# Six gather slots, three sample buffers and first corners two pairs ahead in a deformable convolution with a mixture of experts

## What was changed

There are six slots instead of nine, so a slot comes round every three pairs. `work` keeps its size; the first half of its seventh slot becomes a third buffer for a pair's samples. ScalarE makes the first corners of pair m + 2 in its turn m, where it made those of pair m + 1; it waits for the transposition of pair m - 3 instead of m - 2 before it writes a buffer. At the start the waits that guard the reused parts of `work` move from GpSimd to ScalarE.

```diff
-SLOTS = KK
+SLOTS = 6
+BUFS = 3
...
-        work = sb("work", [P, SLOTS, 4 * C])
+        work = sb("work", [P, KK, 4 * C])
...
+        third = work[:, 6, 0:2 * C].rearrange("p (q c) -> p q c", q=2)
+        def samples(m, q):
+            return third[:, q, :] if m % BUFS == 2 else samp[:, m % BUFS, q, :]
...
                     if first and n == 7:
                         pool.wait_ge(a_t2, G)
-                        pool.wait_ge(a_set, G)
...
-                    act.wait_ge(s_gath[n % SLOTS], 16 * (TILES * i + n // SLOTS + 1))
-                    if q == 0 and not (first and m < 2):
-                        act.wait_ge(s_sT, PAIRS * i + m - 1)
-                    ins = act.activation(samp[:, m % 2, q, :], work[:, n % SLOTS, 0:C], ACT.Copy,
+                    act.wait_ge(s_gath[n % SLOTS], 16 * (TAPS // SLOTS * i + n // SLOTS + 1))
+                    if q == 0 and not (first and m < BUFS):
+                        act.wait_ge(s_sT, PAIRS * i + m - BUFS + 1)
+                    ins = act.activation(samples(m, q), work[:, n % SLOTS, 0:C], ACT.Copy,
                                          scale=set_sb[h][:, at:at + 1])
...
                         if first and m == 0:
-                            pass
-                        elif m + 1 < PAIRS:
-                            first_corner(i, m + 1, first)
+                            act.wait_ge(a_xn, G)
+                        if m + 2 < PAIRS:
+                            first_corner(i, m + 2, first)
                         elif next_:
-                            first_corner(i + 1, 0, False)
+                            first_corner(i + 1, m + 2 - PAIRS, False)
...
-                    dve.scalar_tensor_tensor(samp[:, m % 2, q, :], work[:, n % SLOTS, c * C:(c + 1) * C],
-                                             set_sb[n // HALF][:, at:at + 1], samp[:, m % 2, q, :],
+                    dve.scalar_tensor_tensor(samples(m, q), work[:, n % SLOTS, c * C:(c + 1) * C],
+                                             set_sb[n // HALF][:, at:at + 1], samples(m, q),
                                              ALU.mult, ALU.add).then_inc(s_acc, 1)
...
-                turn(m % 2, [samp[:, m % 2, q, k * P:(k + 1) * P] for q in range(2) for k in range(CC)]).then_inc(s_sT, 1)
+                turn(m % 2, [samples(m, q)[:, k * P:(k + 1) * P] for q in range(2) for k in range(CC)]).then_inc(s_sT, 1)
```

## The computation

```python
x = x + _L0_conv_ref(_ln_c(x), conv_weight, conv_bias, offset_w, offset_b)
t = _to_tokens(x)
t = t + _L0_ffn_ref(_ln_t(t), router_w, w1, b1, w2, b2)
x = _from_tokens(t, x)

# _L0_conv_ref, the samples and their convolution
for dy, dx in ((0, 0), (0, 1), (1, 0), (1, 1)):
    ...
    idx = clip(yi, 0, H - 1) * W + clip(xi, 0, W - 1)
    vals = vmap(gather_one)(xf, idx)
    sampled = sampled + vals * (w * valid)[:, None]
out = einsum('bckhw,ock->bohw', sampled, weight.reshape(O, C, KK))

# _L0_ffn_ref
for e in range(8):
    h = gelu(tokens @ w1[e] + b1[e], approximate=False)
    y = h @ w2[e] + b2[e]
    out = out + combine[:, e:e + 1] * y
```

## Where the time went without the edit

| what | before |
|---|---|
| time, median of 3 (us) | 3113.14 |
| the profiled execution's own time (us) | 3114.25 |
| its span in the trace (us) | 3112.4 |
| granted TensorE clock, mean share of full speed | 0.991 |
| PE, DVE, ACT, POOL busy (share of span) | 97%, 89%, 68%, 50% |
| chain that ended last: PE, DVE, issue, ACT, DMA | 77%, 11%, 6%, 2%, 1% |
| gathers (L402): count, bytes, share of the 16 DMA engines | 1152, 604 MB, 60.2% |
| first corner L484, one 128x256 (ns, median) | 512 |
| corner addition L804, one, 128x256 (ns, mean; two in a row take 0.88 us) | 480 |
| high part L584 / low part on DVE L810 (ns, mean) | 597 / 686 |
| Gelus L542 and L545 / hidden low part L822 (ns, mean) | 684 and 690 / 690 |
| expert addition L833, one of two (ns, mean; two in a row take 0.78 us) | 480 |
| start to start of L1088 in full pairs, in the chain near 1540 us (us) | 4.68, 4.69, 4.69 |

### One profiled run, no edit

One profiled execution on the slowest core, in us unless ns is written; L12 is line 12 of the kernel. 1 busy time (PEld: TensorE's weight loads), 2 busy tenths in 40 slices (PEclk: granted clock), 3 DMA queues, 4 the chain that ended last, 5 costly groups with the idle time before them and its releaser, 6 DMA issues.

```text
span 3112.4 us, 73586 instructions
## 1 busy us (share of the span) xinstructions
PE 3012.7 (97%) x22895; PEld 2802.7 (90%) x22895; DVE 2760.4 (89%) x7815; ACT 2105.2 (68%) x3897; POOL 1549.7 (50%) x1166
## 2 busy tenths in 40 slices
PE   6897899999999999999999999999999999999998
PEld 6896799999999999999999999999999999999997
DVE  5787899999999999999999999999999999999984
ACT  5565666766776766766677676676677676667664
POOL 0003655555555555555555555555555555555540
PEclk9898999999999999999999999999999999999999
DMA  8887777777777777777777777777777777767750
GB/s 242 249 241 236 284 229 223 229 236 233 232 232 231 226 234 229 224 232 238 230 232 231 230 226 235 226 225 234 237 230 230 230 229 232 232 222 228 237 162 14
DMA packets 247929, 702.94 MB, mean 226 GB/s; under 512 B 41387, under 2 KB 74947, under 8 KB 247499
## 3 DMA queue, kind: packets, MB, share of 16 engines
q0 software_dynamic: 165888, 604.05, 60.2%
q1 hardware_dynamic: 81995, 98.33, 10.5%
HBM read 647.41 MB, written 54.87 MB: 226 GB/s over the span
## 4 chain that ended last, share of the span: by engine, by line
PE 77%; DVE 11%; issue 6%; SPq 3%; ACT 2%; DMA 1%; DVEq 0%; POOL 0%; ACTq 0%; POOLq 0%
PE ps L1073 22%; PE ps L1088 20%; PE ps L1104 18%; PE ps L1045 9%; DVE samp L804 5%; DVE moe L833 3%; PE ps L1145 2%; SPq L305 2%; PE ps L1000 1%; DVE h_lo L822 1%; PE ps L1157 1%; DVE sT_lo L810 1%; PE ps L1058 1%; PE ps L1014 1%; ACT moe L498 1%
## 5 line engine op out<-in xcount | busy, mean ns | idle before, releaser
L402 POOL DMA_INDIRECT work<-table,set_a x576 | 737.0, 1280 | 895.1 <-DVE samp L804 527.8
L402 POOL DMA_INDIRECT work<-table,set_b x576 | 810.3, 1407 | 564.2 <-DVE samp L804 436.5
L1073 PE MATMUL ps<-cw,sT_hi 128*128 128x256 f32 x4608 | 873.5, 286 | 14.9 <-ACT sT_lo L503 14.9
L584 ACT ACTIVATE sT_hi<-ps 128x512 fp32r<-128x512 f32 x576 | 343.8, 597 | 737.3 <-PE ps L1045 737.1
L1073 PEld LDWEIGHTS ps<-cw,sT_hi 128*128 128x128 f32 x4608 | 743.6, 190 | 57.2 <-ACT sT_lo L503 18.6
L1088 PE MATMUL ps<-tnT_hi,big 128*128 128x512 f32 x2048 | 767.6, 415 | 1.8 <-ACT moe L545 1.8
L1104 PE MATMUL ps<-big,h_hi 128*128 128x256 f32 x4096 | 746.6, 280 | 6.0 <-DVE moe L833 5.9
L804 DVE SCALAR_TENSOR_TENSOR samp<-work,set_a,samp 128x256 f32<-128x256 f32 x1728 | 720.3, 481 | 12.9 <-ACT samp L484 9.6
L804 DVE SCALAR_TENSOR_TENSOR samp<-work,set_b,samp 128x256 f32<-128x256 f32 x1728 | 718.3, 479 | 10.5 <-ACT samp L484 9.2
L1073 PE MATMUL ps<-cw,sT_lo 128*128 128x256 f32 x2304 | 654.2, 284 | 0.0
L1104 PEld LDWEIGHTS ps<-big,h_hi 128*128 128x128 f32 x4096 | 633.8, 188 | 13.1 <-issue 5.4
(11 more groups left out here) (134 smaller groups left out, 3267.0 us busy)
## 6 DMA issues: line engine op xcount, KB each, us to landing
table<-work SPq DMA_DIRECT2D x128, 256.0 KB, 4.3
work<-in_x SPq DMA_DIRECT2D x32, 512.0 KB, 5.3
xc<-in_x SPq DMA_DIRECT2D x32, 512.0 KB, 4.5
out<-moe SPq DMA_DIRECT2D x64, 256.0 KB, 2.8
work<-table,set_a POOLq DMA_INDIRECT x576, 5.3
work<-table,set_b POOLq DMA_INDIRECT x576, 5.9
moe<-in_w SPq DMA_DIRECT2D x2, 2048.0 KB, 9.7
sets<-small SPq DMA_DIRECT2D x27, 90.0 KB, 4.2
```

The source lines that it names most:

```text
L402: pool.indirect_dma_start(out=work[:, n % SLOTS, :], out_offset=None, in_=table_first if first else table_flat, in_offset=bass.IndirectOff ...
L584: act.activation(sT_hi[:, m % 2, :, :, :].rearrange("p q k n -> p (q k n)"), bank(m % 2), ACT.Copy).then_inc(s_shi, 1)
L1073: ins = pe.matmul(ps[:, 2 + j // 2, (j % 2) * C:(j % 2 + 1) * C], h[:, m % 2, q, k, :], cw[:, t, k, part * C:(part + 1) * C], start=False, ...
```

## Timing with the edit

The edit cost 10.5% of the run time.

| what | before | after |
|---|---|---|
| time, median (us) | 3113.59 | 3438.42 |
| ratio, 95% interval | | 1.1052 [1.1038, 1.1066] |
| span of the profiled execution (us) | 3112.4 | 3454.3 |
| PE, DVE, ACT, POOL busy (share of span) | 97%, 89%, 68%, 50% | 91%, 80%, 62%, 40% |
| granted TensorE clock, mean | 0.991 | 0.968 |

The account below looks back on a forecast made before the run. The prediction took TensorE (97% busy, 4.69 us a full pair) as the bound, VectorE close behind. It added 40 us for full pairs and 90 for low parts: 3113 + 130, less a few won, 3235 us, range 3100 to 3370.

Parts of the forecast that it names:

- Step 1: TensorE's 82 us of waiting for VectorE's samples: at best half goes, giving 3075 us; faster had chance 0.17.
- Step 2: Head of ScalarE's turn: second gather lands 7.5 us after pair m-3's sum; ScalarE, there after about 2.5, stands about 5.
- Step 3: In three of 18 pairs ScalarE makes sT_lo behind the gather wait: 96 TensorE stalls near 1 us, 90 us.
- Step 4: Three-pair loop of 14.1 to 14.6 us: 0.1 us on some 400 full pairs, 40 us; whole sum 130 us.

## Looking back

### Why the size was wrong and the direction right

**The cause.** ScalarE runs its work in program order: a turn for each pair of sample tiles, 18 turns to a group of 512 tokens. The change put a wait for a gather (the DMA that fetches a tile's corners) at the head of each turn, and mostly the gather had not landed: 751 of 1152 first corners waited. With six slots a gather starts when the pair three before is summed, that is, when VectorE has added its last corner. ScalarE asked for it in the turn right behind that sum, and stood there 960 us in all, against 14 before. All else in the turn stood behind it: the copied low part and the high part (a pair's samples are split into the two), the evacuation of the convolution, the Gelus, the normalised tokens. Neither half does it alone: six slots with first corners one pair ahead took 3127.7 us (ratio 1.0046 [1.0029, 1.0063]), nine slots with first corners two pairs ahead 3115.6 us (1.0011 [1.0002, 1.0021]). With the whole change kept and only the call for the first corners moved to the end of the turn, the kernel took 3123.9 us (1.0035 [1.0023, 1.0048]), against 3438.4. That place is just ahead of the next turn, so ScalarE then asks one pair ahead again.

The Trainium skill ("PSUM — Partial Sum Buffer", Engine vs sequencer instructions) says that ScalarE's queue is strictly first in, first out. The trace agrees: the evacuation at 1732.02 us follows two waits of the first corners, 0.96 and 0.84 us, and the copy of a low part.

**Step 1, little to win: right, with a wait counted twice.** The prediction saw at most half of TensorE's 82 us of waiting for samples to be had. The 82 adds the waits of weight loads (49) and of matmuls (33), which overlap: together they cover 50 us of the span. With nine slots and first corners two pairs ahead the matmuls' waits for samples fell to 22 us, and nothing of it showed in the time.

**Step 2, the late gather: the landing right, the standing too long.** It put the second gather's landing at 7.5 us after the sum of the pair three before. The first corner that waits for it starts 7.7 us after the sum (median of 27 groups), and the median landing is 5.2 us from issue, against 5.4 before. The gathers did not become slower; ScalarE asked sooner (5.7 us after that sum, 8.3 before the change) and the gathers started later. But the prediction had ScalarE come 2.5 us after the sum and stand for five. It stood 1.7 us a turn (960 us in 576 turns): delayed by each wait, it came later than 2.5; with nine slots and first corners two ahead, where it hardly waits, it came 3.6 us after the sum. Its idling for the transposition fell meanwhile from 737 to 157 us, which offsets 580 of the 960.

**Step 3, the low parts that ScalarE copies in three of 18 turns: near.** It priced them at 90 us. TensorE's wait for them grew from 14.9 to 78.4 us, by 64. With the low part, the evacuation and the short steps of the normalisation (its square root) all put ahead of the wait, TensorE's wait for low parts fell to 5 us and the kernel took 3338.2 us, 100 less; but that run moved the evacuation too, and of the 3.5 us that a group got back only 2.0 lie in the turns around low parts.

**Step 4, the sum over the turns: this failed.** The prediction put 0.1 us on some 400 full pairs, 40 us, for a loop over three pairs (sum, gather, first corner, high part, Gelus, corners) that barely fits TensorE's 4.69 us a pair. With the 96 low parts that was the whole sum: the other 80 or so of the 576 turns were put at nothing, and no turn had a term for the normalisation of the tokens. The full pairs came out as priced: by the starts of TensorE's convolutions, turns 11 to 16 of a group took 28.7 us in place of 28.1, 0.09 us more each, though the 0.1 was put and not worked out, so that its size is in part luck. What was left at nothing was the largest: turns 0 to 3, in which the tokens are normalised, hold 6.5 of the 10.7 us that a group lost, by estimate 207 us over 32 groups. There the tokens of the group before go from ScalarE (evacuation) to VectorE (statistics), ScalarE (square root), VectorE, ScalarE (normalised tokens) and TensorE, and each of ScalarE's parts stood behind a wait. In one such group VectorE stood 4.92 us for the evacuation and TensorE 2.68 us for the tokens, and since VectorE's corners stood behind its statistics, the next gathers were late as well.

The runs with the call moved less far agree. With the high part as well ahead of the wait the kernel took 3285.7 us (52 less than 3338.2), and with the Gelus and the normalised tokens too 3123.9 us (162 less). Of the 5.2 us a group that were still lost with the Gelus and the tokens behind the wait, 3.7 lie in turns 0 to 3. These steps were taken in that order, the two between are single runs on two chips, and another order might share the loss out otherwise.

**Left out: the clock.** Over 27 groups TensorE stood 182 us longer and was busy 107 us longer, with the same matmuls. About once a group, mostly behind the stall for the normalised tokens, the granted clock fell to 0.50, 1.2 GHz, for 3.4 or 6.8 us: twelve matmuls took 2.56 us in place of 1.43. That was 133 us of these groups, so half of it, 66, is the most that the clock can have added to the 107, most of it in the turns of the normalisation and so part of their 6.5 us a group; the rest may be matmuls that overlap less, which no run separates. In all the mean clock of 0.968 over 3454 us, against 0.991 over 3112, is some 82 us of full speed not granted (110 less 28; this execution was the longest of four, 3456 us), so the clock bears up to that much of the loss. The clock followed the stalls: with the call at the end of the turn it did not fall in these groups at all. The Trainium skill ("TensorE: Matmul & The Clock Gate", What's actually happening) says that the throttled state is the default and that activity releases it; the trace agrees, with 0.50 behind a stretch of 7 us in which TensorE was busy for 3.73, and 1.00 again behind 3.4 us in which it was busy throughout.

**The range.** It ended at 3370 us, and the time was 3438. The direction and the wait at the head of ScalarE's turn were right, and the sum of 130 us was short by 195. By estimate the turns of the normalisation hold 207 us that the sum did not have; against that, the low parts came out at some 64 us in place of 90. Another 10 us are what six slots cost even with the call at the end of the turn, and lie at the start of the second phase.

### What to carry to other kernels

A buffer ring and the place of its consumer's wait are one quantity: count the time from the event that starts the transfer to the point in the consumer's own order where it asks for it, and set it against issue plus landing. A wait at the head of an in-order engine's turn is charged to everything behind it, so price it by the turn with the longest chain through that engine, not by the common one. If the wait can't end in time, ask later, with the consumer last in its turn; here that gave back 315 of 325 us without a slot more, and gave up nothing, since asking earlier was worth nothing even with nine slots.

### What the runs showed of the hardware that was not expected

After the change TensorE was busy for 92% of groups 3 to 29, and still the granted clock fell to 0.50 in 29 stretches of 3.4 or 6.8 us, each behind one stall of 1.8 to 3.1 us. Not every such stall was followed by a fall: with the call for the first corners moved behind the evacuation but still ahead of the high part, 6 of 27 stalls of 2 us or more (2.1 to 2.8 us) were not, and the clock fell 21 times in these groups.
